# Four samples' Gram matrices in one 128-column matmul

**Profile.** One profiled execution on the slowest core, in us unless ns is written; L12 is line 12 of the kernel. 1 busy time (PEld: TensorE's weight loads), 2 busy tenths in 40 slices (PEclk: granted clock), 3 DMA queues, 4 the chain that ended last, 5 costly groups with the idle time before them and its releaser, 6 DMA issues.

```text
span 701.2 us, 12532 instructions
## 1 busy us (share of the span) xinstructions
PE 383.4 (55%) x5364; PEld 294.9 (42%) x5364; DVE 168.3 (24%) x375; ACT 153.0 (22%) x264; POOL 286.0 (41%) x299
## 2 busy tenths in 40 slices
PE   1550931691845829268193663728638194562587
PEld 0440720571724617146171542616426173441476
DVE  3440910160311502125030330304304050010220
ACT  1240210440302403032030421205012041210343
POOL 6545677027063360723607144170442706335001
PEclk9885875695775958569586785857859587595599
DMA  5456232032011310103102041020310211111100
GB/s 144 131 124 173 70 98 53 11 95 53 12 42 28 102 49 8 51 21 100 49 9 53 22 107 39 18 54 23 99 38 21 52 25 44 28 31 45 26 12 13
DMA packets 29295, 38.06 MB, mean 54 GB/s; under 512 B 8954, under 2 KB 19169, under 8 KB 29244
## 3 DMA queue, kind: packets, MB, share of 16 engines
q0 software_dynamic: 9312, 18.94, 10.6%
q1 hardware_dynamic: 16944, 16.78, 8.9%
q10 hardware_dynamic: 2988, 1.56, 0.8%
HBM read 34.16 MB, written 0.01 MB: 49 GB/s over the span
## 4 chain that ended last, share of the span: by engine, by line
PE 52%; issue 41%; DMA 4%; ACT 2%; SPq 0%; DVE 0%; ACTq 0%; DVEq 0%
PE looked_ps L358 18%; PE gram_ps L384 15%; PE mlp_ps L416 9%; PE turned L370 5%; PE mlp_ps L428 4%; DMA gram<-tbl 3%; ACT embT L560 1%; PE mlp_ps L436 1%; ACT gram L215 1%; SPq L233 0%; DMA z<-gram 0%; ACT staged L553 0%; DVE onehot L479 0%; ACT parts L566 0%; ACT embT L225 0%
## 5 line engine op out<-in xcount | busy, mean ns | idle before, releaser
L335 POOL DMA_INDIRECT rows<-tbl,ids_now x288 | 282.1, 980 | 359.4 <-DVE ids_now L470 252.0
L384 PE MATMUL gram_ps<-embT 128*27 128x27 f32 x4096 | 108.7, 206 | 260.4 <-issue 252.1
L384 PEld LDWEIGHTS gram_ps<-embT 128*27 128x27 f32 x4096 | 75.8, 117 | 299.3 <-issue 298.6
L358 PE MATMUL looked_ps<-onehot,parts 125*128 125x512 f32 x512 | 143.3, 431 | 50.9 <-issue 27.2
L479 DVE TENSOR_SCALAR onehot<-ids_wide,row_number 128x512 fp32r<-128x512 int32 x256 | 106.9, 483 | 149.7 <-PE looked_ps L358 122.2
L215 ACT COPY gram<-gram_ps 27x432 f32<-27x432 f32 x124 | 63.4, 511 | 357.8 <-PE gram_ps L384 331.1
L358 PEld LDWEIGHTS looked_ps<-onehot,parts 125*128 125x128 f32 x512 | 101.3, 207 | 75.7 <-issue 54.1
L225 DVE COPY embT<-turned 128x512 f32<-128x512 f32 (+2 forms) x84 | 49.6, 592 | 339.7 <-PE turned L370 339.5
L416 PE MATMUL mlp_ps<-z,w 126*128 126x256 f32 (+1 forms) x216 | 56.0, 401 | 1.9 <-DMA z<-gram 1.9
L370 PE MATMUL turned<-identity,rows 128*128 128x128 f32 x288 | 53.0, 301 | 2.5 <-issue 2.0
L416 PEld LDWEIGHTS mlp_ps<-z,w 126*128 126x128 f32 x216 | 41.7, 218 | 7.4 <-DMA z<-gram 2.2
(11 more groups left out here) (18 smaller groups left out, 41.0 us busy)
## 6 DMA issues: line engine op xcount, KB each, us to landing
ids_wide<-ids_looked SPq DMA_DIRECT2D x32, 256.0 KB
rows<-tbl,ids_now POOLq DMA_INDIRECT x288
gram<-tbl SPq DMA_DIRECT2D x6, 500.0 KB
bottom<-bottomT SPq DMA_DIRECT2D x8, 128.0 KB
gram<-tbl ACTq DMA_DIRECT2D x2, 500.0 KB
z<-gram SPq DMA_DIRECT2D x7, 78.0 KB
w<-W ACTq DMA_DIRECT2D x1, 512.0 KB
z<-gram SPq DMA_DIRECT2D x7, 69.0 KB
```

Source lines behind the costliest of these rows:

```text
L335: pool.indirect_dma_start(rows[p][:, GATHERED.index(f), :], None, tables[f - 1], bass.IndirectOffsetOnAxis(ap=ids_now[p][:, f - 1:f], axis=0),
L358: mm = pe.matmul(looked_ps[n % 2][:], parts[0:VROWS, n, part, HALF_CHUNKS * half + c, :], onehot[half][0:VROWS, c, :], start=(half == 0 an ...
L384: mm = pe.matmul(gram_ps[h][QUAD * c:QUAD * c + F, q, :], e, e, start=True, stop=True)
```

**Old kernel.**

| | before |
|---|---|
| timed, median of 3 runs | 433.67 us (431.08 to 434.4) |
| the profiled execution, its span | 701.2 us |
| TensorE matmuls busy | 383.4 us (55% of the span) |
| TensorE weight loads busy | 294.9 us (42%) |
| VectorE busy | 168.3 us (24%) |
| ScalarE busy | 153.0 us (22%) |
| GpSimd busy | 286.0 us (41%) |
| mean granted TensorE clock | 0.732 of full speed |
| share of the chain of waits: TensorE | 52% |
| share of the chain of waits: issue | 41% |

**Reference program.**

```python
e = jnp.stack([tbl_0[ids[:, 0]], tbl_1[ids[:, 1]],
    ...
    tbl_25[ids[:, 25]]], axis=1)                             # 2048 x 26 x 128
all_emb = jnp.concatenate([bottom_output[:, None, :], embeddings], axis=1)
gram = jnp.einsum('bfd,bgd->bfg', all_emb, all_emb)          # 2048 x 27 x 27
z = gram[:, _TRIU_I, _TRIU_J]                                # 351 pairs
h = jnp.concatenate([z, r_bottom_output], axis=1)            # 2048 x 479
h = jnp.maximum(h @ W_top1 + b_top1, 0.0)                    # 512
h = jnp.maximum(h @ W_top2 + b_top2, 0.0)                    # 256
y = h @ W_top3
```

**Change tried.** The features in `embT` are padded from 27 to 32 with zeros. One matmul now takes four samples: its weights are their 4 x 32 = 128 columns, its moving operand their 4 x 27 = 108 columns. The result has 16 blocks of 27x27, of which the four on the diagonal are wanted. A PSUM tile holds 16 samples, a tile is done in eight units where there were two halves, and each unit is copied out in four copies of 27x108, a diagonal block column each. Two units follow each of four slots of a phase. In the last pair the moves go before the dense layers where they were between them.

```diff
 QUAD = 32
 NQUAD = P // QUAD
-HALVES = 2
-PER_QUAD = P // HALVES // NQUAD
+STACK = 4
+UNITS = 8
+PER_QUAD = P // UNITS // NQUAD
...
-        embT = sb("embT", [P, PAIR, F])
+        embT = sb("embT", [P, PAIR, QUAD])
...
-        gram_ps = [ctx.enter_context(nc.psum_tensor(f"gram_ps{h}", [P, PER_QUAD, F], F32)) for h in range(HALVES)]
+        gram_ps = [ctx.enter_context(nc.psum_tensor(f"gram_ps{h}", [P, PER_QUAD, STACK, F], F32)) for h in range(2)]
...
-        def move_gram_half(engine, copy, moved, i, p, h, quads):
-
-            engine.wait_ge(gram_done, HALVES * (2 * i + p) + h + 1)
+        def move_gram_unit(engine, copy, moved, i, p, u, quads):
+
+            engine.wait_ge(gram_done, UNITS * (2 * i + p) + u + 1)
             for c in quads:
-                s = P * p + (h * NQUAD + c) * PER_QUAD
-                ins = copy(gram[0:F, :, s:s + PER_QUAD],
-                           gram_ps[h][QUAD * c:QUAD * c + F, :, :].rearrange("f s g -> f g s"))
+                s = P * p + (u * NQUAD + c - c % STACK) * PER_QUAD + c % STACK
+                ins = copy(gram[0:F, :, s:s + (PER_QUAD - 1) * STACK + 1:STACK],
+                           gram_ps[u % 2][QUAD * c:QUAD * c + F, :, c % STACK, :].rearrange("f s g -> f g s"))
             ins.then_inc(moved, 1)
...
+            pool.memset(embT[:, :, F:QUAD], 0.0).then_inc(pad_zero, 1)
...
-                if not first:
-                    pe.wait_ge(gram_moved, HALVES * (2 * i + p - 1) + h + 1)
+                if last and u >= 2:
+                    for e in last_moved:
+                        pe.wait_ge(last_moved[e], u - 1)
+                elif not (first and u < 2):
+                    pe.wait_ge(gram_moved, UNITS * (2 * i + p) + u - 1)
                 for q in range(PER_QUAD):
-                    for c in range(NQUAD):
-                        e = embT[:, P * p + (h * NQUAD + c) * PER_QUAD + q, :]
-                        mm = pe.matmul(gram_ps[h][QUAD * c:QUAD * c + F, q, :], e, e, start=True, stop=True)
+                    for c in range(0, NQUAD, STACK):
+                        s = P * p + (u * NQUAD + c) * PER_QUAD + q * STACK
+                        mm = pe.matmul(gram_ps[u % 2][QUAD * c:QUAD * (c + STACK), q],
+                                       embT[:, s:s + STACK, :].rearrange("p s f -> p (s f)"),
+                                       embT[:, s:s + STACK, 0:F], start=True, stop=True)
                 mm.then_inc(gram_done, 1)
 
-
+            def grams_of_slot(i, p, m):
+                for u in range(UNITS * m // M1, UNITS * (m + 1) // M1):
+                    grams(i, p, u)
 
             def look_up_phase(i, q=None, k=None):
                 halves = halves_of(k) if q is not None else []
                 for m in range(max(len(halves), NG)):
-                    if k == 0 and m < HALVES:
-                        grams(i - 1, 1, m)
+                    if k == 0 and m < M1:
+                        grams_of_slot(i - 1, 1, m)
                     if m < len(halves):
                         look_up(q, *halves[m])
-                    if k != 0 and m < HALVES:
-                        grams(i - 1, 1, m)
+                    if k != 0 and m < M1:
+                        grams_of_slot(i - 1, 1, m)
                     if m < NG:
                         turn(i, 0, m)
...
-                    if grams_of is not None and m < HALVES:
-                        grams(grams_of, 0, m)
+                    if grams_of is not None:
+                        grams_of_slot(grams_of, 0, m)
...
             def look_up_phase(i, q=None, k=None):
-                for h in range(HALVES):
-                    move_gram(i - 1, 1, h)
+                for u in range(UNITS):
+                    move_gram(i - 1, 1, u)
                 if k == 1:
                     place_lookups(q, 0, 0)
```

More of the change, by code:

```diff
@@ L74 @@
 NQUAD = P // QUAD
-HALVES = 2
-PER_QUAD = P // HALVES // NQUAD
+STACK = 4
+UNITS = 8
+PER_QUAD = P // UNITS // NQUAD
+assert PER_QUAD * STACK * F <= 512
 PAIR = 2 * P
@@ L181, in tower @@
         gram_moved = sem("gram_moved")
-        last_moved = sem("last_moved")
+        pad_zero = sem("pad_zero")
+        last_moved = {e: sem(f"last_moved_{e}") for e in ("act", "dve")}
         last_packed = {q: sem(f"last_packed_{q}") for q in LAST_PACKS}
@@ L230, in pack_last @@
             engine.wait_ge(h1_done, M1 * LAST)
-            engine.wait_ge(last_moved, 2 * HALVES)
+            for e in last_moved:
+                engine.wait_ge(last_moved[e], UNITS)
             for f, g, row, n in LAST_PACKS[queue]:
@@ L293, in pack @@
                         load_bottom(j + 1, b)
-                sp.wait_ge(gram_moved, HALVES * moved)
+                sp.wait_ge(gram_moved, UNITS * moved)
                 for f, g, row, n in TRIPLES:
@@ L371, in turn, with grams @@
                 mm.then_inc(group_turned, 1)
-            def grams(i, p, h, first=False):
+            def grams(i, p, u, first=False, last=False):
                 pe.wait_ge(group_placed, NG * (2 * i + p + 1))
@@ L378, in grams @@
                 pe.wait_ge(lookup_placed, NPLACES * (i + 1))
-                if not first:
-                    pe.wait_ge(gram_moved, HALVES * (2 * i + p - 1) + h + 1)
-                for q in range(PER_QUAD):
-                    for c in range(NQUAD):
-                        e = embT[:, P * p + (h * NQUAD + c) * PER_QUAD + q, :]
-                        mm = pe.matmul(gram_ps[h][QUAD * c:QUAD * c + F, q, :], e, e, start=True, stop=True)
+                if last and u >= 2:
+                    for e in last_moved:
+                        pe.wait_ge(last_moved[e], u - 1)
+                elif not (first and u < 2):
+                    pe.wait_ge(gram_moved, UNITS * (2 * i + p) + u - 1)
+                for q in range(PER_QUAD):
+                    for c in range(0, NQUAD, STACK):
[3 more added lines that the diff above has]
+                                       embT[:, s:s + STACK, 0:F], start=True, stop=True)
                 mm.then_inc(gram_done, 1)
+            def grams_of_slot(i, p, m):
+                for u in range(UNITS * m // M1, UNITS * (m + 1) // M1):
+                    grams(i, p, u)
             def look_up_phase(i, q=None, k=None):
@@ L439, in _ @@
             pe.wait_ge(identity_ready, 1)
+            pe.wait_ge(pad_zero, 1)
             for n in range(NL):
@@ L444, in _ @@
                     turn(0, p, g, True)
-            for h in range(HALVES):
-                grams(0, 0, h, True)
+            for u in range(UNITS):
+                grams(0, 0, u, True)
             look_up_phase(1, 1, 0)
@@ L457, in _ @@
             look_up_phase(LAST)
-            for h in range(HALVES):
-                grams(LAST, 0, h)
+            for u in range(UNITS):
+                grams(LAST, 0, u)
             mlp(LAST - 1, 0, turn_of=LAST)
-            for h in range(HALVES):
-                grams(LAST, 1, h)
+            for u in range(UNITS):
+                grams(LAST, 1, u, last=True)
             mlp(LAST, 1, P, 0)
@@ L485, in place_bottom @@
                 if not first:
-                    dve.wait_ge(gram_done, 2 * HALVES * i)
+                    dve.wait_ge(gram_done, 2 * UNITS * i)
                 dve.tensor_copy(embT[:, :, 0], bottom[b][:]).then_inc(bottom_placed, 1)
@@ L490, in place @@
                 if g == 0:
-                    dve.wait_ge(gram_done, HALVES * (2 * i + p - 1))
+                    dve.wait_ge(gram_done, UNITS * (2 * i + p - 1))
                 place_group(dve, dve.tensor_copy, i, p, g)
@@ L542, in _ @@
             turn_of_pair(LAST, 1)
-            for h in range(HALVES):
-                move_gram_half(dve, dve.tensor_copy, last_moved, LAST, 1, h, range(NQUAD // 2, NQUAD))
+            for u in range(UNITS):
+                move_gram_unit(dve, dve.tensor_copy, last_moved["dve"], LAST, 1, u, range(NQUAD // 2, NQUAD))
         @block.scalar
@@ L582, in _, with move_gram @@
                 act.dma_start(tile[:], dram).then_inc(weights_loaded, 16)
-            def move_gram(i, p, h, first=False):
-                if p == 0 and h == 0 and not first:
+            def move_gram(i, p, u, first=False):
+                if p == 0 and u == 0 and not first:
                     act.wait_ge(z_packed, PACKED * i)
-                move_gram_half(act, act.copy, gram_moved, i, p, h, range(NQUAD))
+                move_gram_unit(act, act.copy, gram_moved, i, p, u, range(NQUAD))
             def mlp(j, column, width=PAIR, grams_of=None, first=False):
@@ L597, in mlp @@
                                    bias=bias1[:, m:m + 1]).then_inc(h1_ready, 1)
-                    if grams_of is not None and m < HALVES:
-                        move_gram(grams_of, 0, m)
+                    if grams_of is not None:
+                        for u in range(UNITS * m // M1, UNITS * (m + 1) // M1):
+                            move_gram(grams_of, 0, u)
                 for m in range(M2):
@@ L628, in look_up_phase @@
```

(12 more changed lines are left out.)

**Forecast.** The prediction took TensorE to bound the kernel and added 2 us for the Gram matmuls and 16 us of stalls behind ScalarE's copies to 433.67 us, about 450 us, range 415 to 480.

**Outcome.** The kernel now needs 12.2% more time.

The kernel after takes 487.01 us (485.08 to 488.34) against 433.59 us (the median of four runs; that of three was 433.67): a ratio of 1.1224, 95% interval 1.1174 to 1.1274, 53.4 us slower. Its profiled execution has a span of 484.5 us, next to its timed runs, so its trace can be read as it stands; that of the kernel before could not (701.2 us for 433.67).

The account below looks back on a forecast made before the run.

Parts of the forecast that it names:

- TensorE bounds this kernel.: Kernel before: the chain of waits runs over TensorE matmuls or stretches where TensorE waits for nothing shown.
- Some 93 us for the Grams as timed: Gram matmuls of the kernel before: 433.67 us timed less 340 us for the rest of the span.
- 14 ns a pass or 58 us, from a burst: Small Gram matmuls, undisturbed: 83 passes on the chain in 1.20 us, 58 us for 4096.
- An estimated 93 ns a pass, 95 us for 1024: Stacked Gram matmuls: 108 moving columns, scaled from 110 ns for a 128-column pass.
- So TensorE gains about nothing: Gram matmuls on TensorE: stacking leaves their time about the same, counted as +2 us.
- ScalarE's copies: Moving a Gram tile: 32 copies of 240 ns for 8 of 511 ns, 7.7 us a tile for 4.1.
- TensorE's wait for staging: Look-up phases, before the third look-up: up to 4.5 us of stall in each of seven, half counted, 16 us.
- The sum: Whole kernel: 433.67 + 2 + 16 = about 450 us.
- The way to the other side: Grams starved of instructions when timed: 125 us before, 95 after, ScalarE keeping up, 404 us; over 1% faster given 0.27.

**Why the prediction missed the size.**

The main cause, stated outright: the change lengthens TensorE's own chain, with its waits for ScalarE, by 84 us, from 402.92 to 487.32 us when 56 of the 288 gathers are left out of both kernels. Before the change GpSimd's gathers set the time at 433 us (without those 56 it fell by 30.4 us); after it TensorE does (without them it stayed at 487). The loss of 53.4 us is what the longer chain overshoots that floor by. Two things lengthen it. The stacked matmul is dearer, 110.6 ns a pass for four small ones of 10 to 13 ns each: with the new units and copies kept and only the small matmuls put back, the kernel took 457.72 us, 29.3 us less. The small copies account for most of the rest: with half of them left out the kernel after took 467.04 us, and the one with small matmuls went from 457.72 to 439.77 us.

Two lines of the trace of the kernel before bear on what follows: its gathers on the page, and one half of 64 samples (128 small passes) in order of time.

```profile
L335 POOL DMA_INDIRECT rows<-tbl,ids_now x288 | 282.1, 980 | 359.4 <-DVE ids_now L470 252.0
```

```profile
355.52 1.27 PE L384 MATMUL gram_ps<-embT 128*27 128x27 f32 x128
```

Point by point:

- "TensorE bounds this kernel." This was the first step to fail. The profiled execution of the kernel before lasted 701.2 us against 433.67 timed, with 252.1 us of idle time before the Gram matmuls, and in it GpSimd sat idle for 359.4 us before its gathers; in a timed run they have no such slack. Half of the small matmuls left out saved 2.6 us; 56 gathers left out saved 30.4 us. By itself this error made the forecast too long, since the floor hid 30 us of what the change cost.
- "Some 93 us for the Grams as timed", by subtracting the rest of the span from the timed median. A remainder like that takes in every wait of the true bound. With 56 gathers left out, in a trace that is not stretched, the small passes were busy for 56.7 us with 24.0 us of idle time before them, and leaving out 1920 of them saved 30.2 us, 15.7 ns each or some 64 us for 4096 by that rate. The prediction had a nearer figure, 14 ns a pass or 58 us, from a burst, and went by the remainder. That figure was near by luck: it took the burst for 83 passes in 1.20 us, where 83 are those of the burst that lay on the chain; the burst held 128 in 1.27 us, 9.9 ns each or 41 us for 4096, and the rest of the 64 us is idle time between bursts and slower ones.
- "An estimated 93 ns a pass, 95 us for 1024", scaling a 128-column turn to 108 moving columns. The pass took 110.6 ns, and with only 54 moving columns still 107.5 ns: the moving columns don't set it, and the operand that stayed the same is the 128 weight columns. By that spacing 1024 passes are 113 us. Their records were busy for 130.7 us, since those of one group overlap the next operation's (16 passes fill 1.93 us of records and 1.77 us of the chain) and a few ran at the lower clock (16 from 429.07 us on took 3.72 us at a granted clock of 0.50). The Trainium skill, "TensorE: Matmul & The Clock Gate", section "LDWEIGHTS (loading the stationary operand)", says that a weight load's time goes by its number of columns, about columns / 1.2 ns; by that, an estimate for 128 columns is 107 ns, and the trace agrees (107.5 ns). For 27 columns the same rule gives 22.5 ns, and small passes, which go to four groups of 32 partitions in turn, came closer than that: 128 in 1.27 us, 9.9 ns each. Either their loads overlap or the rule does not hold for them; no run tells which.
- "So TensorE gains about nothing", 93 us becoming 95: this term of +2 us is the one that was mis-sized most, and the step that put the time above the range. In the two kernels with 56 gathers left out, the busy time of Gram passes went from 56.7 to 133.5 us, while the idle time before them fell only from 24.0 to 18.9 us: +72 us in place of +2.
- ScalarE's copies: the mechanism was right, and its size nearly. A copy was taken for 240 ns and took 340 (a line through the old copy and a 256-element copy of another kind was too steep). TensorE's wait for staging, ScalarE's copy that the next look-up needs, was put at up to 4.5 us in seven phases and counted at half, 16 us. It measured 22.3 us in six phases, at most 3.8 us each, where the kernel before with fewer gathers had 0.3 us. The sum left out what came with it: 8.7 to 9.7 us of waits for moved units, and look-up passes behind a wait at a lower granted clock (0.63 for 1.00: 3.05 us for eight passes against 1.83).
- The sum: 2 + 16 = 18 us was forecast for what was 84 us without the floor of the gathers, of which about 30 us were hidden by it. Slower was right, but by the copies alone: with the small matmuls put back, only 24.1 of the 53.4 us remained.
- The way to the other side, small matmuls starved of instructions in the timed runs, did not come: gaps without a releaser before the Gram passes were 14.6 us in the kernel before with fewer gathers. They grew to 66.5 us when every small matmul was issued twice; why is open.

Not settled: how the 84 us divide exactly between stacking and copies, since each hides part of the other (quicker matmuls wait longer for copies), and what the padding of `embT` to 32 and the new order in the last pair cost: neither was tried alone.

**What to carry to other kernels.**

When a profiled execution is far longer than the timed one, don't read the bound from it or get a term by subtraction: look for each engine's own stream (here 288 gathers at 0.94 + 0.30 us) and ask which would be the longest without the stretch. Stacking small matmuls saves instructions, but each stacked pass loads all its weight columns, useful or not: four passes of 10 to 13 ns became one of 110.6 ns. Cutting a PSUM tile into smaller units multiplies the copies, and 340 ns for a quarter of what took 511 ns nearly triples their engine's work (63.4 to 168.6 us).

**What the runs showed of the hardware.**

- Small float32 passes of 27 by 27 written to four partition groups in turn took 10 to 13 ns each in a burst (128 in 1.27 us; 32 in 0.35 to 0.43 us), though the mean record of one is 198 ns long: the spacing, not the record, is their price.
- Where TensorE had waited for ScalarE (busy for 3.21 of 7.00 us), the granted clock behind the wait was 0.63, and eight look-up passes took 3.05 us; at 1.00 they took 1.83.
- Halving the moving columns of 1024 passes made the kernel slower, 498.19 against 487.01 us, with a mean granted clock of 0.866 against 0.915. Leaving out half of the small matmuls in the kernel before also came with a lower one, 0.868 to 0.874 in nine of ten runs against 0.882 to 0.897. Whether less work on TensorE is the reason was not tested further.
- The stretch of the kernel before under the profiler (1.62 times) did not come back: with twice as many small matmuls the span was 529.9 us for 534.77 timed, so the number of instructions alone does not explain it.
